# Scaling of the weight blocks in the linear attention stage: ACT in place of Pool

**Trace summary.** The page is one execution under the profiler, slowest core; times in us unless marked ns, Lnnn a source line. Parts: engine busy times, 40 slices in busy tenths (PEclk is TensorE's granted clock), DMA queues, the critical chain, the costliest instruction groups (busy, mean ns, idle before and its releaser), DMA issues. The chain is left out here.

```text
span 3155.9 us, 60639 instructions
## 1 busy us (share of the span) xinstructions
PE 2835.2 (90%) x17802; PEld 2510.0 (80%) x17864; DVE 2127.6 (67%) x5254; ACT 1665.9 (53%) x4343; POOL 1525.6 (48%) x1862
## 2 busy tenths in 40 slices
PE   5999999996699948999999999599999999749995
PEld 4888888885599937888888888488888888639995
DVE  6555555555777867888887888555555555577776
ACT  4555555554344416666666766355555555434441
POOL 2534344453474556676676766233333232137456
PEclk9999999998699969999999999799999999969997
DMA  4434332123474320000000000000000000047543
GB/s 135 157 99 140 116 129 94 57 86 133 147 247 146 105 82 21 1 22 8 18 12 1 21 1 1 27 14 14 15 11 18 1 14 1 25 182 238 163 129 111
DMA packets 149713, 232.41 MB, mean 74 GB/s; under 512 B 17617, under 2 KB 123730, under 8 KB 142482
## 3 DMA queue, kind: packets, MB, share of 16 engines
q1 hardware_dynamic: 92224, 113.57, 10.8%
q0 software_dynamic: 25056, 85.55, 8.7%
q10 hardware_dynamic: 32114, 29.24, 2.8%
HBM read 134.20 MB, written 94.11 MB: 72 GB/s over the span
## 5 line engine op out<-in xcount | busy, mean ns | idle before, releaser
L575 POOL TENSOR_TENSOR f2at_e<-f2at_e,f2at_rden 128x512 f32<-128x512 f32 (+3 forms) x256 | 176.3, 720 | 477.5 <-DVE f2at_rden L1019 477.5
L575 POOL TENSOR_TENSOR f1at_e<-f1at_e,f1at_rden 128x512 f32<-128x512 f32 (+3 forms) x256 | 176.2, 718 | 365.4 <-DVE f1at_rden L1019 357.5
L575 POOL TENSOR_TENSOR aa_e<-aa_e,aa_rden 128x512 f32<-128x512 f32 (+3 forms) x256 | 214.2, 864 | 136.1 <-DVE aa_rden L1026 136.1
L848 ACT ACTIVATE f1at_e<-f1at_s_ps,f1at_nmax 128x512 f32<-128x512 f32 (+3 forms) x256 | 132.7, 525 | 126.2 <-DVE f1at_nmax L993 126.2
L848 ACT ACTIVATE f2at_e<-f2at_s_ps,f2at_nmax 128x512 f32<-128x512 f32 (+3 forms) x256 | 132.7, 525 | 125.9 <-DVE f2at_nmax L993 125.9
L993 DVE TENSOR_REDUCE f2at_nmax<-f2at_s_ps 128x1 f32<-128x512 f32 (+3 forms) x256 | 113.2, 483 | 100.5 <-PE f2at_s_ps L701 100.4
L993 DVE TENSOR_REDUCE f1at_nmax<-f1at_s_ps 128x1 f32<-128x512 f32 (+3 forms) x256 | 113.2, 483 | 100.3 <-PE f1at_s_ps L701 100.2
L1036 DVE TENSOR_TENSOR f1at_pt_lo<-f1at_t_ps,f1at_pt_hi 128x384 fp32r<-128x384 f32 (+1 forms) x192 | 103.7, 596 | 96.2 <-ACT f1at_pt_hi L866 96.2
L1036 DVE TENSOR_TENSOR f2at_pt_lo<-f2at_t_ps,f2at_pt_hi 128x384 fp32r<-128x384 f32 (+1 forms) x192 | 103.7, 596 | 96.2 <-ACT f2at_pt_hi L866 96.2
L1010 DVE CUSTOM_DVE_ANT_0 aa_e<-aa_s_ps,block_mask 128x384 f32<-128x384 f32 (+3 forms) x256 | 120.5, 490 | 70.0 <-PE aa_s_ps L86 62.0
L972 DVE SCALAR_TENSOR_TENSOR aa_relu_z<-aa_exp_z,aa_relu_z 128x512 f32<-128x512 f32 x128 | 156.3, 1221 | 5.3 <-ACT aa_relu_z L837 5.3
(11 more groups left out here) (511 smaller groups left out, 11595.2 us busy)
## 6 DMA issues: line engine op xcount, KB each, us to landing
yrows<-f1at_zero SPq DMA_DIRECT2D x21, 1792.0 KB, 9.5
wsplit<-f1at_split_cut POOLq DMA_DIRECT2D x18, 1088.0 KB
f1m_ws<-wsplit SPq DMA_DIRECT2D x18, 1088.0 KB, 7.2
f2m_ws<-wsplit SPq DMA_DIRECT2D x18, 1088.0 KB, 7.0
yrows<-f1m_yo ACTq DMA_DIRECT2D x111, 128.0 KB
yrows<-f2m_yo ACTq DMA_DIRECT2D x111, 128.0 KB
f1at_split_raw<-wraw_in POOLq DMA_DIRECT2D x18, 608.0 KB, 6.3
x<-x_in SPq DMA_DIRECT2D x4, 512.0 KB, 5.0
```

What stands on the lines that cost most here:

```text
L575: last = pool.tensor_tensor(w, w, rden[:, n % 2, int(linear), i:i + 1].to_broadcast([P, WIDTH[i]]), ALU.mult)
L848: last = act.activation(e[:, buf, E_AT[i]:E_AT[i] + WIDTH[i]], s_ps[:, (SU * n + unit) % S_BANKS, start:start + WIDTH[i]], ACT.Exp, bias=n ...
```

**Old kernel.**

| what | value |
| --- | --- |
| time, median of 3 runs | 3171.12 us (3166.02 to 3180.0) |
| the profiled execution's own time | 3157.48 us |
| span of its profile | 3155.9 us |
| busy PE, DVE, ACT, POOL | 2835.2, 2127.6, 1665.9, 1525.6 us |
| granted TensorE clock, mean | 0.955 |
| first and last scaling of `aa_e` on Pool | start at 1210.3 and 1980.3 us |

**Task.**

```python
scores = jnp.einsum('bhntk,bhnsk->bhnts', q_b, k_b) * SCALING
attn = jax.nn.softmax(scores.astype(jnp.float32), axis=-1).astype(dt)
local = jnp.einsum('bhnts,bhnsk->bhntk', attn, v_b)      # inside blocks of 64 tokens
phi = lambda z: jnp.clip(jax.nn.elu(z * ps + pb) + 1.0, 0.0, 10.0)
...
def step(carry, xs):                                     # over the blocks of a sequence
    S, Z = carry
    pk, vn, pq = xs
    S = S + jnp.einsum('bhtk,bhtv->bhkv', pk, vn)
    Z = Z + pk.sum(axis=-2)
    num = jnp.einsum('bhtk,bhkv->bhtv', pq, S)
    den = jnp.maximum(jnp.einsum('bhtk,bhk->bht', pq, Z), EPS)[..., None]
    return ((S, Z), (num / den).astype(dt))
...
return hybrid @ Wo + bo                                  # hybrid = local + glob
```

**Change tried.** In the linear stage Pool no longer scales `e`; ACT does, with four Copy activations in place whose scale is the column of reciprocals, each raising a new semaphore `e_scaled`. On ACT they stand after the copies of the turned blocks of the step before and ahead of the copy of V. Pool waits for `e_scaled` before it adds the local weights. The two softmax stages keep Pool's scaling.

```diff
--- before.py
+++ after.py
@@ -490,6 +490,7 @@
             phi_q_hi, phi_q_done, phi_k_done = sem("phi_q_hi"), sem("phi_q_done"), sem("phi_k_done")
             phi_step = sem("phi_step")
             pool_step = sem("pool_step")
+            e_scaled = sem("e_scaled")
             bias_added = sem("bias_added")
         block = ctx.enter_context(nc.Block())
 
@@ -572,12 +573,8 @@
                 pool.wait_ge(rden_done, STEPS * g + n + 1)
                 for i in DOWN:
                     w = e[:, n % 2, E_AT[i]:E_AT[i] + WIDTH[i]]
-                    last = pool.tensor_tensor(w, w, rden[:, n % 2, int(linear), i:i + 1].to_broadcast([P, WIDTH[i]]),
-                                              ALU.mult)
-                    if linear:
-                        last.then_inc(pool_step, 1)
-                if not linear:
-                    last.then_inc(normed, 1)
+                    last = pool.tensor_tensor(w, w, rden[:, n % 2, 0, i:i + 1].to_broadcast([P, WIDTH[i]]), ALU.mult)
+                last.then_inc(normed, 1)
 
             def add_local(g, n):
 
@@ -585,7 +582,8 @@
                 pool.tensor_tensor(loc[:, n % 2, :, :], loc[:, n % 2, :, :],
                                    rden[:, n % 2, 0, :].unsqueeze(2).to_broadcast([P, TPS, P]),
                                    ALU.mult).then_inc(pool_step, 1)
-                pool.wait_ge(pool_step, (1 + TPS) * (STEPS * g + n + 1))
+                pool.wait_ge(pool_step, STEPS * g + n + 1)
+                pool.wait_ge(e_scaled, TPS * (STEPS * g + n + 1))
                 for i in DOWN:
                     w = e[:, n % 2, E_AT[i] + P * i:E_AT[i] + P * i + P]
                     last = pool.tensor_tensor(w, w, loc[:, n % 2, i, :], ALU.add)
@@ -607,7 +605,7 @@
                     split_arrive(g, SPLIT_STEPS.index(n))
                 if side and n - 2 in SPLIT_STEPS:
                     split_left(g, SPLIT_STEPS.index(n - 2))
-                if not last or n < STEPS:
+                if not linear and (not last or n < STEPS):
                     normalise(g, n)
                 if linear and (not last or n + 1 < STEPS):
                     q_features_lo(g, n + 1)
@@ -865,6 +863,13 @@
                     at, w = turned_columns(tiles)
                     act.activation(pt_hi[:, at], t_ps[:, unit, 0:w], ACT.Copy).then_inc(t_hi, 1)
 
+            def normalise(g, n):
+
+                act.wait_ge(rden_done, STEPS * g + n + 1)
+                for i in DOWN:
+                    w = e[:, n % 2, E_AT[i]:E_AT[i] + WIDTH[i]]
+                    act.activation(w, w, ACT.Copy, scale=rden[:, n % 2, 1, i:i + 1]).then_inc(e_scaled, 1)
+
             def out_hi(g, n):
                 act.wait_ge(pv_done, STEPS * g + n + 1)
                 if n % GROUP == 0 and n:
@@ -892,6 +897,8 @@
                     turned_hi(g, n - 1)
                 if projects and not linear:
                     qk_part(g, 1, n + 1)
+                if scored and linear:
+                    normalise(g, n)
                 b, t = v_unit(n)
                 if not last or b < SEQS:
                     v_part(g, b, t, v_at(n))
```

**After the run.** Run time stayed within half a per cent, up by 0.31%.

The changed kernel took 3180.41 us (median of 19 runs, 3174.2 to 3191.56), the kernel before 3172.22 us (19 runs, 3162.27 to 3180.0). The ratio is 1.0031, with a 95% interval of 1.0021 to 1.0041: 8.2 us slower between the medians, 9.8 us by the ratio. The two profiled executions differ by more than that (spans of 3190.0 and 3155.9 us). Of these 34.1 us the linear stage holds 12.7 us; 7.3 us lie ahead of it and 14.1 us behind it, where nothing was changed, and are not read as an effect. TensorE's granted clock was 1.00 through the stage in both profiles, so the clock is no cause.

A forecast was written before the change was run, and what follows sets the result against it. The linear stage was taken as bound by an almost slackless loop beside TensorE: V projection, ACT's copy of V, VectorE's features, scores. Late copies added 48 x 0.2 = 10 us: 3171 + 10 = 3181 us, between 3160 and 3203.

The forecast's parts named there:

- The four copies would outlast ACT's idle time by 0 to 0.4 us, likeliest 0.2, in each of 48 steps.: Linear stage, ACT ahead of V's copy: copies of 1.7 to 2.1 us against 1.69 us idle; 10 us more in all.
- V's copy, the features and the scores move by as much.: Linear stage, behind ACT's scaled copies: V's copy, VectorE's feature sum and TensorE's scores come 0 to 0.4 us later, likeliest 0.2.
- TensorE's extra work hides it in the 16 steps with the output projection.: Linear stage, every fourth step: the output projection's extra TensorE work covers the copies' delay, so these 16 steps add nothing.
- Nothing else was added.: Linear stage: the only work counted as added was four scaled copies on ACT, 1280 columns; no cost for Pool's new wait.
- Removing Pool's 3.39 us a step gains next to nothing.: Linear stage, Pool: little of the removed scaling is on the path, since Pool still waits 1.17 us for VectorE's local reciprocals.
- The contention that stays.: VectorE's feature sum L972, 1.79 us against 0.69 for L985: Pool's low part of the features runs beside it and stays.

**Why the prediction was right in its total and wrong in where it arises.**

The time was forecast at 3181 us, 10 us more than before, and measured at 3180.4 us (3172.2 before), a ratio of 1.0031 (1.0021 to 1.0041). The sum held, but by luck: the cost of the late copies was mis-sized and laid on the wrong steps, a second cost was left out, and the two misses cancelled.

**Main cause, measured.** ACT's four scaled copies stand in program order ahead of V's copy. They take 1.92 to 1.96 us, overlap their neighbours on ACT at both ends, and so need 1.65 us of idle time. In the step after an output projection ACT had only 1.17 us free there, so V's copy starts 0.49 us late; VectorE's features and TensorE's scores follow it, and that step grows from 10.36 to 10.85 us. With Pool scaling as before and ACT doing the same copies into a tile that nobody reads, the step took 10.84 us, the 58 steady steps of the stage 7.0 us more than before (9.8 us more in the changed kernel), and the whole kernel 1.0023 of before (1.0012 to 1.0035). With ACT scaling only the two wide blocks, in 1.28 us, no copy of V was late, the step took 10.37 us, and the kernel 1.0002 of before (0.9990 to 1.0015).

- *The four copies would outlast ACT's idle time by 0 to 0.4 us, likeliest 0.2, in each of 48 steps.* This is the step that failed, in both of its terms. The price: three turned copies of 1.37 us and four exponentials of 2.1 us were taken to bound it between 1.7 and 2.1 us. The span from the start of the first copy to the end of the last, 1.92 to 1.96 us, lies there, but the hole of 1.69 us runs from the end of one instruction to the start of the next, and what the copies took of such a stretch was 1.65 us, below the lower bound. The place: one hole of 1.69 us was taken for all steps. It holds 1.65 us, so in most ordinary steps V's copy starts 0.03 us behind the V projection, as before, and the copies cost nothing. V's copy is late, by 0.4 to 0.55 us, in 22 steps: 14 of the 16 behind an output projection, where the hole is 1.17 us, and 8 others near the start of a group of heads or beside the splitting of weights. For comparison, the Trainium skill ("ScalarE: Activation LUTs", What ACT_TABLE_LOAD costs) gives 186 ns plus 0.833 ns a column for an activation, 93 ns more for a per-row operand, and an overlap of 93 ns between two in a row; an estimate from it for the four blocks is 4 x 186 + 1280 x 0.833 + 4 x 93 - 3 x 93 = 1903 ns, and the trace agrees with its 1.92 to 1.96 us.
- *V's copy, the features and the scores move by as much.* Right where the copy is late: 0.50 us of waiting on VectorE, and 0.49 us on the step. The Trainium skill ("PSUM — Partial Sum Buffer", Engine vs sequencer instructions) says that ScalarE's queue is strictly first in, first out; by that rule V's copy can't pass the scaled copies though its data is there, and the trace agrees.
- *TensorE's extra work hides it in the 16 steps with the output projection.* Right in the main: in three of them V's copy was 0.4 us late, but with only ACT's extra copies added these steps took no longer. What was missed is the step behind: its V projection ends earlier against ACT's turned copies, so the hole is 1.17 us in place of 1.69 in exactly that step. That this comes from TensorE's extra work is likely, since it is in the step behind that work, but no run tested it.
- *Nothing else was added.* Missed. Pool got a second semaphore to wait for between multiplying the local weights and adding them. A register instruction stands between the two and carries the wait for the multiplication, and the additions start 0.16 us behind the multiplication in place of 0.08. They release the turn, for which TensorE was waiting already (0.32 us, now 0.40), so ordinary steps took about 0.1 us more. Such an instruction put alone into the kernel before cost 3.2 us over 58 of the steps, and with the new wait moved ahead of the multiplication 3.3 of 9.8 us came back: a third of the loss.
- *Removing Pool's 3.39 us a step gains next to nothing.* Right: with the scaling left out on both engines the kernel took 1.0002 of before (0.9989 to 1.0014). Its 58 steady steps gained 3.0 us in all, in steps in which Pool also splits weights and at the end of the stage; the changed kernel did not show that gain, and why was not measured.
- *The contention that stays.* Right: the feature sums on VectorE took 156.3 us before and 156.9 us after, and the one beside Pool's low part of the features took 1.79 us in both. Pool's scaling had not slowed the other feature sum at all: it took 0.68 us in the steps in which the scaling ran beside it, and 0.68 us with Pool idle.

So 48 x 0.2 us of late copies was forecast. Found were 7 us from late copies in a third of the steps and 3 us from the register instruction that carries Pool's wait.

**What to carry to other kernels.**

Measure the hole into which work is to be moved in every kind of step, not in one: each kind pays for itself, and the shortest may lie behind the step in which everything has slack. Compare like with like: a hole runs from an end to a start, and instructions that overlap their neighbours need less of it than their own span (1.65 us for 1.96 here). When work moves to another engine, look at the waits it leaves behind: a new semaphore between two dependent instructions can move the first wait onto a register instruction, while the same wait a little earlier was free here. Two parts of a long copy can fit where the whole does not (that kernel was no slower than before, and no faster), so split the work between the engines by the size of the hole.

**What had not been expected of the hardware.**

- A satisfied wait between Pool's multiplication and its additions was free when it stood on an instruction of its own that ran while the multiplication was at work: the gap stayed at 0.08 us. The gap was 0.16 us when a register instruction carried the wait for the multiplication, and the addition came behind it. The Trainium skill ("PSUM — Partial Sum Buffer", Engine vs sequencer instructions) sets instructions that the sequencer runs by itself apart from those of the engine; here one of the former cost 0.08 us when the wait between two dependent ones hung on it.
- The cost of a late copy of V is spread over two steps. With only ACT's copies added they took 0.48 and 0.04 us more, and with Pool's new wait moved ahead of the multiplication 0.42 and 0.10 us: 0.52 us in both. In the latter TensorE's V projection ended 0.10 us later in the second step.
- Beside Pool's scaling VectorE's feature sum took 0.68 us, as with Pool idle; beside Pool's low part of the features it took 1.79 us. So the slower sum went with one kind of work on Pool and not with the other.
- The start of a new group of heads took between 18.2 and 20.2 us in the first two of its three cases, and the kernels differed there by up to 2 us, the one without scaling as well (19.94 us once). With one profile of each kernel it is open whether this is noise; it would have hidden an effect of 3 us in the total.
